# Three of four time-step spread pairs made one batch ahead on GpSimd, in three buffers, with their chain on VectorE at step 27

### What does this kernel compute?

```python
xn = layernorm(x)
# mixer: projection, causal convolution over 4 tokens, SiLU, state scan in chunks, gated norm
dt  = clip(softplus(dt_raw + dt_bias), 1e-4, 0.5)     # per token and head, 4 heads
cum = cumsum(A * dt)                                   # per chunk
decay[i, j] = exp(cum[i] - cum[j])                     # for j <= i
s = (rmsnorm(y_intra(decay) + y_inter(states)) * silu(z)) @ W_out
# mixture of experts: 64 experts, the best 8 of each token, plus a shared one
h = silu(xn @ W_up[e]);  routed = sum_e (h @ W_down[e]) * cw[:, e]
out = x + s * silu(shared + routed)
```

### Which lines change?

The spreads of pairs 0 to 2 of the next batch move into `enter` on GpSimd, at steps 31, 32 and 33; pair 3 stays in `scan`, at step 3. The buffers of the spreads grow from two to three. The VectorE chain that makes `da` moves from step 32 to step 27. To make room, one of the landing areas for the weights at the start becomes a part of `decay`; the low split that reads it moves from step 8 to step 2 of the first batch, and the decays of the first batch wait for it.

```diff
--- before.py
+++ after.py
@@ -27,6 +27,8 @@
 DEPTH = 4
 
 HIDS = 3
+
+SPREADS = 3
 
 
 class Signal:
@@ -123,7 +125,7 @@
         dtr, dt_ = sb("dtr", [P, J, H]), sb("dt_", [P, J, H])
         da = sb("da", [P, J, H])
         da_hi, da_lo = sb("da_hi", [P, J, H], F32R), sb("da_lo", [P, J, H], F32R)
-        spread_hi, spread_lo = sb("spread_hi", [P, 2, H, P], F32R), sb("spread_lo", [P, 2, H, P], F32R)
+        spread_hi, spread_lo = sb("spread_hi", [P, SPREADS, H, P], F32R), sb("spread_lo", [P, SPREADS, H, P], F32R)
         grown = sb("grown", [P, 2, J, H])
         decay = sb("decay", [P, J, H, P])
         biased, top8, replaced = sb("biased", [P, J, E]), sb("top8", [P, J, 8]), sb("replaced", [P, J, E])
@@ -143,7 +145,7 @@
         hid, prod = sb("hid", [P, HIDS, T]), sb("prod", [P, DEPTH, T])
         ph, pl = sb("ph", [P, DEPTH, T], F32R), sb("pl", [P, DEPTH, T], F32R)
         gate_t = sb("gate_t", [P, T])
-        landing = sb("landing", [P, 4, NP // 4 * P])
+        landing = sb("landing", [P, 3, NP // 4 * P])
         x_res = sb("x_res", [P, J, D])
 
         bank = [ctx.enter_context(nc.psum_tensor(f"bank{i}", [P, 512], F32)) for i in range(8)]
@@ -179,8 +181,8 @@
         DOWN_SLOT = [2, 3, 4, 4, 5, 6, 8, 9, 11, 12, 12, 13, 15, 16, 16, 18, 19, 20, 20, 20, 24, 24, 24, 25, 26,
                      27, 30, 31, 31, 32, 33, 35, 35]
 
-        WHEN = {"taps": [2, 3, 4, 4, 3, 5], "xc": [5, 7], "spread": [0, 1, 3, 4], "decay": [6], "stats": [12],
-                "xn": [15], "xl": [16], "dt": [24], "dt_exp": [25], "dt_rest": [32], "route": [24, 25],
+        WHEN = {"taps": [2, 3, 4, 4, 3, 5], "xc": [5, 7], "spread": [31, 32, 33, 3], "decay": [6], "stats": [12],
+                "xn": [15], "xl": [16], "dt": [24], "dt_exp": [25], "dt_rest": [27], "route": [24, 25],
                 "sigmoid": [24, 26, 27, 28, 29, 29, 30, 30]}
 
         def slot_of(fill):
@@ -297,7 +299,7 @@
 
         CONSTANTS = 13
 
-        HIGHS_LATER, LOWS_LATER, LAST_UP_LOW = [2, 4, 6], [7, 11, 16], 8
+        HIGHS_LATER, LOWS_LATER, LAST_UP_LOW = [2, 4, 6], [7, 11, 16], 2
 
         def merge(*parts):
 
@@ -377,7 +379,8 @@
 
         land = [prod[:, 0:2, :].rearrange("p a t -> p (a t)"), hid[:, 0:2, :].rearrange("p a t -> p (a t)"),
                 xc[:, :, :].rearrange("p g t -> p (g t)"), decay[:, 0:2, :, :].rearrange("p j h t -> p (j h t)"),
-                landing[:, 0, :], landing[:, 1, :], landing[:, 2, :], landing[:, 3, :]]
+                decay[:, 2:4, :, :].rearrange("p j h t -> p (j h t)"),
+                landing[:, 0, :], landing[:, 1, :], landing[:, 2, :]]
         ident2 = cw_cat[:, 0, 0, :]
         land_proj = mix[:, :, :, :].rearrange("p a h t -> p (a h t)")[:, 0:WP]
         land_su, land_sd = gate_t[:, 0:F], gate_t[0:F, P:P + D]
@@ -468,20 +471,24 @@
                 pool.tensor_scalar(var_e[:, :], mv[:, :, 1], LN_EPS, None, ALU.add).then_inc(var_ready.sem, 1)
                 var_ready.wait(pool, b)
                 pool.tensor_tensor(rstd[:, :], var_e[:, :], minus_half[:, :], ALU.pow).then_inc(rstd_ready.sem, 1)
+                for j in range(SPREADS):
+                    yield WHEN["spread"][j]
+                    da_step.wait(pool, b)
+                    filled["between"].wait_previous(pool, b)
+                    spread_da(b, j)
+
+            def spread_da(b, j):
+
+                for part, spread in ((da_hi, spread_hi), (da_lo, spread_lo)):
+                    pool.tensor_tensor(spread[:, j % SPREADS, :, :], upper[:, :].unsqueeze(1).to_broadcast([P, H, P]),
+                                       part[:, j, :].bitcast(F32).unsqueeze(2).to_broadcast([P, H, P]), ALU.mult)\
+                        .then_inc(spread_ready.sem, 1)
 
             def scan(b):
-                def spread_da():
-                    for j in range(J):
-                        yield WHEN["spread"][j]
-
-                        da_step.wait(pool, b)
-                        after(filled["between"], pool, b, j - 2) if j >= 2 else filled["between"].wait_previous(pool, b)
-                        for part, spread in ((da_hi, spread_hi), (da_lo, spread_lo)):
-                            pool.tensor_tensor(spread[:, j % 2, :, :], upper[:, :].unsqueeze(1).to_broadcast([P, H, P]),
-                                               part[:, j, :].bitcast(F32).unsqueeze(2).to_broadcast([P, H, P]), ALU.mult)\
-                                .then_inc(spread_ready.sem, 1)
-
-                yield from spread_da()
+                yield WHEN["spread"][SPREADS]
+                filled["between"].wait(pool, b, 0)
+                spread_da(b, SPREADS)
+
 
                 def chunk_inputs(j):
                     q = j % 2
@@ -620,6 +627,8 @@
                 def decays():
                     yield WHEN["decay"][0]
 
+                    if first(b):
+                        wait_split(act, 4)
                     filled["cum"].wait(act, b)
                     yint_ready.wait_previous(act, b)
                     stated_ready.wait_previous(act, b)
@@ -1066,8 +1075,8 @@
                     wait_bank(pe, b, "between", j, alone)
                     spread_ready.wait(pe, b, 2 * j + 1)
                     o = bank_of("between", j)[:, :]
-                    pe.matmul(o, later[:, :], spread_lo[:, j % 2, :, :].rearrange("p h t -> p (h t)"), start=True, stop=False)
-                    pe.matmul(o, later[:, :], spread_hi[:, j % 2, :, :].rearrange("p h t -> p (h t)"), start=False, stop=True)\
+                    pe.matmul(o, later[:, :], spread_lo[:, j % SPREADS, :, :].rearrange("p h t -> p (h t)"), start=True, stop=False)
+                    pe.matmul(o, later[:, :], spread_hi[:, j % SPREADS, :, :].rearrange("p h t -> p (h t)"), start=False, stop=True)\
                         .then_inc(filled["between"].sem, 1)
 
                 def chunk_inputs(j):
```

### Where does the old version spend its time?

The page is one execution under the profiler, slowest core; times in us unless marked ns, Lnnn a source line. Parts: engine busy times, 40 slices in busy tenths (PEclk is TensorE's granted clock), DMA queues, the critical chain, the costliest instruction groups (busy, mean ns, idle before and its releaser), DMA issues.

```text
span 677.1 us, 10566 instructions
## 1 busy us (share of the span) xinstructions
PE 610.6 (90%) x2872; PEld 487.6 (72%) x2872; DVE 551.2 (81%) x1129; ACT 444.6 (66%) x843; POOL 400.6 (59%) x396
## 2 busy tenths in 40 slices
PE   2388999799997999989998999979999799998996
PEld 2266787588875887768876888758887588766885
DVE  3789968887888968979699787888788896897853
ACT  5696466764867557775578657686486755776544
POOL 2187754866547746665548655486654774665473
PEclk9999999899998999979999899989999899997999
DMA  7100100001000010001000010000101000010000
GB/s 282 36 1 0 32 0 1 16 0 32 1 16 1 1 32 1 17 0 32 1 0 17 0 32 2 2 15 1 32 1 32 0 1 2 0 32 0 2 1 15
DMA packets 14680, 11.78 MB, mean 17 GB/s; under 512 B 992, under 2 KB 13472, under 8 KB 14624
## 3 DMA queue, kind: packets, MB, share of 16 engines
q1 hardware_dynamic: 13968, 10.88, 4.9%
q10 hardware_dynamic: 656, 0.24, 0.2%
HBM read 9.02 MB, written 2.10 MB: 16 GB/s over the span
## 4 chain that ended last, share of the span: by engine, by line
PE 37%; POOL 27%; issue 27%; DVE 5%; DMA 1%; ACT 1%; POOLq 0%; ACTq 0%; DVEq 0%
POOL pl L360 13%; PE bank L1012 8%; PE bank L1013 8%; PE bank L1014 8%; POOL spread_hi L480 5%; POOL spread_lo L480 5%; PE bank L1153 4%; PE bank L1115 3%; DMA gate_t<-ws_down 1%; POOL yg L515 1%; PE bank L1119 1%; PE bank L1083 1%; PE bank L1124 1%; PE bank L1078 1%; POOL rs L524 1%
## 5 line engine op out<-in xcount | busy, mean ns | idle before, releaser
L940 DVE TENSOR_TENSOR prod<-hid,bank 128x512 f32<-128x512 f32 x256 | 172.4, 676 | 49.1 <-ACT hid L663 41.5
L360 POOL TENSOR_TENSOR pl<-prod,ph 128x512 fp32r<-128x512 f32 x112 | 149.6, 1344 | 85.2 <-ACT ph L672 75.6
L663 ACT ACTIVATE hid<-bank 128x512 f32<-128x512 f32 x256 | 151.8, 597 | 35.2 <-PE bank L1014 33.5
L672 ACT ACTIVATE ph<-prod 128x512 fp32r<-128x512 f32 x224 | 140.5, 630 | 43.3 <-DVE prod L940 23.8
L360 DVE TENSOR_TENSOR pl<-prod,ph 128x512 fp32r<-128x512 f32 (+1 forms) x152 | 135.1, 893 | 3.5 <-ACT ph L672 1.7
L1012 PE MATMUL bank<-pl,dn_hi 128*128 128x512 f32 (+1 forms) x264 | 108.0, 409 | 22.9 <-POOL pl L360 16.8
L1012 PE MATMUL bank<-xl,up_hi 128*128 128x512 f32 (+1 forms) x264 | 116.6, 442 | 0.2 <-ACT hid L663 0.2
L1014 PE MATMUL bank<-xh,up_hi 128*128 128x512 f32 (+1 forms) x264 | 107.1, 406 | 0.0
L1013 PE MATMUL bank<-xh,up_lo 128*128 128x512 f32 (+1 forms) x264 | 106.8, 405 | 0.0
L1153 PE MATMUL bank<-CW,stair 128*128 128x512 f32 x256 | 104.2, 412 | 2.6 <-DVE prod L940 1.7
L1013 PE MATMUL bank<-ph,dn_lo 128*128 128x512 f32 (+1 forms) x264 | 105.0, 398 | 0.0
(11 more groups left out here) (151 smaller groups left out, 983.0 us busy)
## 6 DMA issues: line engine op xcount, KB each, us to landing
x_tok<-x SPq DMA_DIRECT2D x8, 256.0 KB, 3.1
x_res<-x SPq DMA_DIRECT2D x8, 256.0 KB, 3.3
out<-S SPq DMA_DIRECT2D x8, 256.0 KB, 2.3
landing<-w_down SPq DMA_DIRECT2D x3, 512.0 KB, 11.5
prod<-w_up SPq DMA_DIRECT2D x1, 512.0 KB, 7.2
hid<-w_up SPq DMA_DIRECT2D x1, 512.0 KB, 8.4
xc<-w_up SPq DMA_DIRECT2D x1, 512.0 KB, 9.4
decay<-w_down SPq DMA_DIRECT2D x1, 512.0 KB, 10.2
```

The costliest lines, as they stand in the source:

```text
L360: eng.tensor_tensor(pl[0:n, p % DEPTH, :], prod[0:n, p % DEPTH, :], ph[0:n, p % DEPTH, :].bitcast(F32), ALU.subtract).then_inc(low_ready[l ...
L663: act.activation(hid[:, p % HIDS, :], bank[U_BANK[p % len(U_BANK)]][:, :], ACT.Silu).then_inc(u_read.sem, 1)
L672: act.activation(ph[0:n, p % DEPTH, :], prod[0:n, p % DEPTH, :], ACT.Copy).then_inc(high_ready["act"].sem, 1)
L940: dve.tensor_tensor(prod[:, p % DEPTH, :], hid[:, p % HIDS, :], bank[C_BANK[p % len(C_BANK)]][:, :], ALU.mult)\
```

### How long did it take before?

| what | value |
|---|---|
| time, median of 3 runs | 676.64 us (676.53 to 679.12) |
| the profiled execution's own time, and its span | 678.85 us, 677.1 us |
| PE busy | 610.6 us (90%) |
| DVE busy | 551.2 us (81%) |
| ACT busy | 444.6 us (66%) |
| POOL busy | 400.6 us (59%) |
| spread operations on POOL | 64, median 1.49 us |
| POOL idle at the end of the fourth batch, ahead of L536 | 9.49 us |
| granted PE clock, 292 to 296 us | 0.50 |
| granted PE clock, mean of the execution | 0.972 |

### What was predicted before the run?

TensorE, busy 90% of the span, was taken to carry the kernel. 28 us gained at batch starts less 22 us lost to chain and stretched low parts gave 6 us faster: 671 us, range 661 to 682.

### What happened to the run time?

| | before | after |
|---|---|---|
| time, median of 4 runs | 677.26 us (676.53 to 679.12) | 712.66 us (707.88 to 714.75) |
| span of the profiled execution | 677.1 us | 711.6 us |
| from VectorE's product into `S` to that of the next batch, middle batches | 80.7 and 79.7 us in turn | 85.3 us |
| granted PE clock, mean | 0.972 | 0.956 |

A forecast was written before the change was run, and what follows sets the result against it.

The forecast's parts named there:

- The start of a batch: TensorE and ScalarE waits at a batch's start: 3.5 us taken as saved per batch, over 8 batches 28 us.
- The chain would land nearly wholly on the path: VectorE's time-step chain, 2.95 us and free today, at step 27 meets no idle time; nearly all of it costs.
- The spreads would stretch VectorE's last low parts "a little": Batch's end: spreads beside the last low parts; with the chain 3.2 us in 7 batches, 22 us lost.
- The unfavourable case of the forecast: Clock still falls, 2.6 us per batch back; last low parts take twice as long, 4 us per batch lost: 684 us.
- whether it would still fall at the start of a batch: TensorE's granted clock after the batch-start wait: about 4.2 us saved per batch if it stays up, 2.6 if it falls.

### Why was the prediction wrong?

The forecast was 671 us, 6 us faster: 28 us gained at the starts of the batches, 22 us lost at their ends. The kernel took 712.66 us, 35 us slower. The main cause: VectorE's chain of time steps, moved from behind the batch's last low part (the part of the weighted products that VectorE splits off for TensorE's down products) to step 27, where VectorE has no idle time, makes the end of each batch late, and the early spreads and the clock add to that. In its old place it ran under TensorE's last products and cost nothing. With the chain put back at step 32 and the early spreads kept, the kernel took 654.99 us. All of the loss, and 22 us more, hang on the chain's place.

The kernels below give the sum; the 21.7 us of the first step are against the kernel before as timed beside it (676.69 us). The two columns on the right are TensorE's time in the profiled execution, means over the seven passages from one batch to the next: the end of a batch from the up product of pair 26 to that of pair 2 of the next batch, its start from there to the up product of pair 9.

| kernel | us | end | start | what the step adds to the time |
|---|---|---|---|---|
| the kernel before | 677.26 | 20.6 | 21.5 | |
| early spreads, chain at step 32 | 654.99 | 20.7 | 18.5 | 21.7 less than before: the early spreads alone |
| chain at step 27, spreads wait for the last low part | 679.55 | 24.5 | 17.4 | 24.6: the chain's place |
| the same, spreads beside VectorE, TensorE's waits filled | 698.80 | 27.3 | 17.4 | 19.2: contention of VectorE and GpSimd |
| the change as made | 712.66 | 29.2 | 17.4 | 13.9: the granted clock |
| for comparison: only the chain moved, spreads as before | 712.8 | 25.2 | 21.6 | |

From the kernel before to the changed one the starts give back 4.1 us each, 29 us, the ends cost 8.5 us each, 60 us, and the stretch up to pair 26 of the first batch is 3.1 us longer. The step of 24.6 us is not the ends alone: they cost 3.9 us each, 27 us, the starts give back 7, and the first up product of the kernel comes at 32.8 instead of 26.9 us; why it does is not shown. The terms of the forecast one by one:

- **The start of a batch, forecast at 3.5 us saved in each, 28 in all: right.** TensorE's waits of 2.23 and 1.50 us (for a low part that GpSimd had behind three spread pairs, and for the fourth spread) fell to 0.89 and 0.50, the clock stayed up there, and the starts are 29 us shorter in sum. With the chain at step 32 the early spreads end 6 us behind VectorE's product into `S` (its last step of a batch) and not 7 us ahead of it; there the starts are 3.1 us shorter each, and the kernel gains 21.7 us.
- **The chain would land nearly wholly on the path: right in kind, short in size.** It was sized at 2.95 us, its length in the old place. In the new place it lasts 4.35 us, since two of its operations run beside GpSimd's low parts and take 0.75 and 0.93 us instead of 0.16 and 0.17. With spreads that wait, it made the end of a batch 3.9 us longer. With 0.8 us less of chain there, the end was 0.8 us shorter: it lands once.
- **The spreads would stretch VectorE's last low parts "a little" (3.2 us for both less 2.95 for the chain): the step that failed first.** They stretched two low parts from 1.28 to 2.71 us, and three routing operations, which the forecast had not looked at, from 0.42, 0.29 and 0.43 to 1.01, 1.01 and 1.14 us. All of them are done one behind another ahead of TensorE's last products: 3.5 us per batch. At a held clock that was 2.8 us at the end of a batch and 19.2 us in all. The unfavourable case of the forecast had 4 us for chain and contention together; they came to 6.7.
- **The clock was looked for in one place only: the step that failed besides.** The forecast asked whether it would still fall at the start of a batch. It did not; it fell at the end, first behind a new wait of 2.92 us, for the product that VectorE has behind the chain, and then behind one of 1.76 us, for a high part that comes from a late product of VectorE; behind each, matmuls started 0.43 us apart. The first fall cost nothing; it lies ahead of the wait of 1.76 us. In the second end, where it came alone, TensorE took 27.3 us, as with the waits filled by spare products. Where the second fall came too, in five of seven ends, it took 29.6 to 29.9 (the first end, with the first fall alone, 28.0). The end of the fourth batch, 9.2 us longer than before, is thus 3.8 of chain, 2.9 of contention and 2.5 of clock, against 3.2 forecast for all.
- **No slack was the warning.** That VectorE had almost no idle time from 258 to 272 us was read and priced at the chain's own length. But a term that pushes TensorE over a wait can come back larger: with 0.8 us less chain per batch (four of its operations left out) the changed kernel was 19.3 us faster. Of this 6 us are the work left out, and about 13 are the second fall of the clock, which no longer came.

The trace shows the contention's form. The low parts and the routing steps, all of whose inputs lie in SBUF, stretch beside GpSimd's spreads, the cast among them with a single input (0.29 to 1.01 us). `prod`, which takes one input from PSUM, kept 0.68 to 0.69 us beside them, and a reciprocal of 64 elements kept 0.53 beside GpSimd's low parts. GpSimd's spreads slowed too: 1.04 us each where they waited for VectorE's last low part, 1.57 and 1.48 for the two beside those low parts. The Trainium skill, page "SBUF — State Buffer", section "SBUF: two separate sides", says that the port pair shared by VectorE and GpSimd is "an exclusive lock, not a bandwidth split", taken by VectorE's operations in a two-port mode or, against a GpSimd operation that reads SBUF, with two SBUF inputs; the trace agrees with the lengths of 2.71 against 1.28 us. Of the clock, the rows show two levels, 1.00 and 0.50; the Trainium skill, page "TensorE: Matmul & The Clock Gate", section "What's actually happening", names them as 2.4 and 1.2 GHz and ties them to how busy the array was, which fits that the filled waits kept the clock at 1.00.

The chain at step 27 alone, with the spreads in their old place, took 712.8 us, 36 us more than before, nearly the same total by another sum. Its ends are 4.5 us longer, 32 us in all: 3.9 of chain in each, and 1.2 of clock in the four of seven that lost 3.4 us of it. Its starts are as long as before and give nothing back. Holding the clock at its ends with spare products (714.6 us) gained those 5 us and lost 3 of them again, 0.4 in each end, where the spare products stood in the way of products that were ready; the starts were 0.5 us longer each besides, which is not explained.

What stays open: why a wait of 2.92 us brings the clock down in every batch of the changed kernel, and in four of seven where the spreads wait; and why the second fall of the changed kernel's clock is missing at the first two ends.

### What carries over to other kernels?

An operation chain that runs while its engine would idle anyway is free there; before it is moved to feed another engine earlier, look for what stands right behind the new place. Here GpSimd's spreads could start 3.3 us earlier with the chain where it was, and that alone made the kernel 3.3% faster. Size a moved operation by what will run beside it, not by its old row, and list every operation of VectorE whose inputs all lie in SBUF, casts included, in the stretch that GpSimd's work moves into. Where a new wait brings the clock down, look whether TensorE has work that is ready behind it: there the slow matmuls cost time (2.5 us here), and ahead of another wait they cost none.

### What did the runs show of the hardware that had not been expected?

- TensorE was faster for doing more: 20 spare products per batch in its waits made the kernel 13.9 us faster, with 0.4 us of clock lost instead of 30.8.
- Lost clock was not lost time: the first fall of each batch's end, 1.7 us of clock, cost nothing that shows (27.3 us with it and without it), the second, 3.4 us of clock, cost 2.5.
- The same wait of 2.92 us, with TensorE busy 1.08 of 4 us around it, was followed by a granted clock of 0.50 in one kernel and of 1.00 in the other in the batch shown. The kernels differ only in when the spreads begin, and the batches in their length, 85.3 against 80.0 us.
- VectorE's operations on 16 elements per partition, 0.16 to 0.17 us each, took 0.75 and 0.93 us beside GpSimd's low parts of 1.3 us. They were held up by 0.59 and 0.76 us, as long as a low part of 512 elements beside the spreads (0.72 us).
